# An odd tile and a half tile made as one product in SBUF, the half tile's low part on GpSimd

## The edit

The odd tile and the half tile become one product of 1024 elements per partition, written to SBUF (ztile has two halves now). ScalarE rounds the half tile from there instead of from PSUM. Its low part is formed by GpSimd, at the start of each layer, in place, on partitions 0 to 63, and the high part stays on 64 to 127; the weights are arranged to match. TensorE's two matmuls of the half tile come after place 5 instead of place 2. The tile `half` is gone: the two fold additions write in place.

```diff
-HALF_AT = 2
+HALF_AT = 5
...
-        ztile = sb("ztile", [128, N])
+        ztile = sb("ztile", [128, 2, N])
...
 # GpSimd
+            def low_half(s, layer):
+                pool.wait_ge(half_high, 2 * s + layer + 1)
+                pool.tensor_tensor(zlast[0:H, :], ztile[0:H, 1, :], zlast[0:H, :].bitcast(FP32),
+                                   ALU.subtract).then_inc(half_low, 1)
...
                 for layer in range(2):
                     done = 0
+                    low_half(s, layer)
                     for o in range(XPAIRS):
...
 # ScalarE
-                act.wait_ge(half_ready, 2 * s + layer + 1)
+                act.wait_ge(tile_ready, 2 * s + layer + 1)
                 wait_past(act, half_done, 2 * s + layer)
-                act.activation(zlast[:, :], zp[:, 0, :], ACT.Copy).then_inc(half_high, 1)
+                act.activation(zlast[:, :], ztile[:, 1, :], ACT.Copy).then_inc(half_high, 1)
...
 # VectorE
                 if grp.kind == "T":
                     wait_past(dve, main_done, grp.tile_free)
-                    dve.tensor_tensor(ztile[:, :], xb[:, T1 - 2, :], h[:, :], ALU.mult).then_inc(tile_ready, 1)
-                    wait_past(dve, vector_low, len(places("V")) * s + sum(place[0] < grp.layer for place in places("V")))
-                    dve.tensor_tensor(zp[:, 0, :], xb[:, T1 - 1, :], h[:, :], ALU.mult).then_inc(half_ready, 1)
+                    wait_past(dve, half_low, 2 * s + grp.layer)
+                    dve.tensor_tensor(ztile[:, :, :], x, wide, ALU.mult).then_inc(tile_ready, 1)
...
                 elif grp.kind == "V":
                     wait_past(dve, vector_low, grp.vector_done - 1)
-                    dve.wait_ge(half_low, 2 * s + grp.layer + 1)
                     dve.tensor_tensor(zp[:, :, :], x, wide, ALU.mult).then_inc(full_ready, 1)
...
-            def low_half(s, layer):
-                dve.wait_ge(half_high, 2 * s + layer + 1)
-                dve.tensor_tensor(zlast[H:128, :], zp[H:128, 0, :], zlast[H:128, :].bitcast(FP32),
-                                  ALU.subtract).then_inc(half_low, 1)
...
                     product(h, s, grp)
-                    if o == 1:
-                        low_half(s, layer)
...
 # TensorE
-                    ins = pe.matmul(bank, wtile_sb[:, grp.layer, :], ztile[:, :], start=True, stop=False)
+                    ins = pe.matmul(bank, wtile_sb[:, grp.layer, :], ztile[:, 0, :], start=True, stop=False)
```

More of the change, by code:

```diff
@@ L157, in build @@
         sum2 = sb("sum2", [128, N])
-        half = sb("half", [128, 2, N // 2])
         feat = sb("feat", [128, 2, BT])
@@ L194, in build @@
         tile_ready = sem("tile_ready")
-        half_ready = sem("half_ready")
         full_ready = sem("full_ready")
@@ L442, in fold @@
                 pool.wait_ge(done, ADDS * (bt + 1))
-                pool.tensor_tensor(half[:, i, :], total[:, 0:N // 2], total[:, N // 2:N], ALU.add).then_inc(folded, 1)
+                pool.tensor_tensor(total[:, 0:N // 2], total[:, 0:N // 2], total[:, N // 2:N], ALU.add).then_inc(folded, 1)
                 wait_past(pool, top_sum[0], bt)
                 pool.wait_ge(folded, 4 * bt + 2 * i + 1)
-                pool.tensor_tensor(feat[:, i, :], half[:, i, 0:BT], half[:, i, BT:2 * BT], ALU.add).then_inc(folded, 1)
+                pool.tensor_tensor(feat[:, i, :], total[:, 0:BT], total[:, BT:2 * BT], ALU.add).then_inc(folded, 1)
             def low_part(grp):
@@ L748, in _ @@
             dve.wait_ge(w_split, 1)
-            dve.tensor_tensor(wlast_low[0:H, :, :], wlast_sb[0:H, :, :], wlast_high[0:H, :, :].bitcast(FP32),
+            dve.tensor_tensor(wlast_low[H:128, :, :], wlast_sb[H:128, :, :], wlast_high[H:128, :, :].bitcast(FP32),
                               ALU.subtract).then_inc(w_split, 1)
-            dve.tensor_copy(wlast_low[H:128, :, :],
-                            dense_sb[H:128, 0:2 * L].rearrange("p (t l) -> p t l", l=L)).then_inc(w_split, 1)
+            dve.memset(wlast_low[0:H, :, :].bitcast(FP32), 0.0).then_inc(w_split, 1)
             for i in range(len(SPLIT)):
@@ L778, in _ @@
             dve.wait_ge(folded, 4 * (NBT - 1))
-            dve.tensor_tensor(half[:, 1, :], sum2[:, 0:N // 2], sum2[:, N // 2:N], ALU.add).then_inc(last_folded, 1)
+            dve.tensor_tensor(sum2[:, 0:N // 2], sum2[:, 0:N // 2], sum2[:, N // 2:N], ALU.add).then_inc(last_folded, 1)
             dve.wait_ge(last_folded, 2)
             dve.wait_ge(top_sum[0], NBT - 1)
-            dve.tensor_tensor(feat[:, 1, :], half[:, 1, 0:BT], half[:, 1, BT:2 * BT], ALU.add).then_inc(last_folded, 1)
+            dve.tensor_tensor(feat[:, 1, :], sum2[:, 0:BT], sum2[:, BT:2 * BT], ALU.add).then_inc(last_folded, 1)
         @block.tensor
```

## The program it belongs to

```python
e = jnp.stack([tbl_0[ids[:, 0]], ..., tbl_38[ids[:, 38]]], axis=1)      # 1024 x 39 x 16
h = x                                                                   # x = e
for i, (W, b) in enumerate(zip(Ws, bs)):
    z = jnp.einsum('bfd,bgd->bfgd', x, h)
    cur = jax.nn.relu(jnp.einsum('bfgd,fgl->bld', z, Wr) + b[None, :, None])
    if i != n - 1:
        h, direct = cur[:, :L // 2], cur[:, L // 2:]                    # 64 and 64 channels
    else:
        direct = cur
    outs.append(direct)
z = jnp.concatenate(outs, axis=1).sum(-1)                               # over the 16 values
# z and dense_ctx then pass three dense layers: 272 -> 512 -> 256 -> 1
```

## Where the time went without the edit

| what | value |
|---|---|
| profiled execution, its own time | 1316.41 us |
| span of its trace | 1314.6 us |
| TensorE matmul busy | 1211.5 us (92%) |
| TensorE weight load busy | 787.2 us (60%) |
| VectorE busy | 1160.6 us (88%) |
| GpSimd busy | 980.6 us (75%) |
| ScalarE busy | 710.3 us (54%) |
| granted TensorE clock | 9 tenths or more in nearly every slice |
| gathers on GpSimd (x312) | 296.4 us busy, 950 ns each, 97.0 us idle before them |
| chain that ended last, by engine | PE 33%, DVE 24%, issue 21%, ACT 11%, POOL 8% |

### One profiled run, no edit

One profiled execution on the slowest core, in us unless ns is written; L12 is line 12 of the kernel. 1 busy time (PEld: TensorE's weight loads), 2 busy tenths in 40 slices (PEclk: granted clock), 3 DMA queues, 4 the chain that ended last, 5 costly groups with the idle time before them and its releaser, 6 DMA issues.

```text
span 1314.6 us, 15880 instructions
## 1 busy us (share of the span) xinstructions
PE 1211.5 (92%) x4412; PEld 787.2 (60%) x4412; DVE 1160.6 (88%) x1097; ACT 710.3 (54%) x877; POOL 980.6 (75%) x649
## 2 busy tenths in 40 slices
PE   0289899999999999999999999999999999999997
PEld 0246566666666655666666666666656666666665
DVE  3179899998999999999999999999999999999995
ACT  0145655556555565556555566555555665555553
POOL 7678778977888768886788778887689865664563
PEclk9999899999999999999999999999999999999998
DMA  6166655555665545566555556655456664555540
GB/s 168 43 232 207 230 189 199 181 172 185 230 231 190 191 150 191 198 230 229 173 195 172 179 202 230 229 168 198 153 185 219 231 230 165 197 176 180 196 160 1
DMA packets 116267, 245.97 MB, mean 187 GB/s; under 512 B 11314, under 2 KB 23587, under 8 KB 112260
## 3 DMA queue, kind: packets, MB, share of 16 engines
q1 hardware_dynamic: 99364, 238.40, 51.4%
q0 software_dynamic: 9984, 2.58, 2.5%
q10 hardware_dynamic: 6880, 4.53, 1.3%
HBM read 232.68 MB, written 12.78 MB: 187 GB/s over the span
## 4 chain that ended last, share of the span: by engine, by line
PE 33%; DVE 24%; issue 21%; ACT 11%; POOL 8%; DVEq 1%; DMA 1%; ACTq 1%; POOLq 0%
PE acc L824 11%; DVE zfull L703 10%; PE acc L818 10%; PE acc L835 8%; POOL emb L428 6%; ACT zhigh L556 5%; DVE zlow L715 5%; DVE zp L707 3%; ACT h L565 3%; DVE zlast L721 3%; DVE zp L700 3%; PE acc L806 2%; POOL zlow_pool L451 2%; ACT dir L565 1%; DVE ztile L698 1%
## 5 line engine op out<-in xcount | busy, mean ns | idle before, releaser
L451 POOL TENSOR_TENSOR zlow_pool<-zfull,zhigh 128x1024 fp32r<-128x1024 f32 x256 | 609.3, 2398 | 220.1 <-ACT zhigh L556 219.3
L824 PE MATMUL acc<-zhigh,whigh 128*128 128x512 f32 x896 | 391.3, 437 | 39.8 <-ACT zhigh L556 39.0
L428 POOL DMA_INDIRECT emb<-in_tbl,idx x312 | 296.4, 950 | 97.0 <-issue 87.2
L824 PE MATMUL acc<-zhigh,wlow 128*128 128x512 f32 x896 | 354.3, 395 | 0.0
L703 DVE TENSOR_TENSOR zfull<-xb,h 128x1024 f32<-128x1024 f32 x256 | 305.9, 1216 | 2.0
L556 ACT ACTIVATE zhigh<-zfull 128x1024 fp32r<-128x1024 f32 x256 | 270.9, 1058 | 62.1 <-DVE zfull L703 49.4
L556 ACT ACTIVATE zhigh<-zp 128x1024 fp32r<-128x1024 f32 x192 | 196.4, 1023 | 199.7 <-DVE zp L707 172.0
L715 DVE TENSOR_TENSOR zlow<-zp,zhigh 128x1024 fp32r<-128x1024 f32 x192 | 234.2, 1220 | 31.2 <-ACT zhigh L556 30.8
L824 PEld LDWEIGHTS acc<-zhigh,whigh 128*128 128x128 f32 x896 | 170.0, 190 | 131.2 <-ACT zhigh L556 91.0
L707 DVE TENSOR_TENSOR zp<-xb,h 128x1024 f32<-128x1024 f32 x192 | 235.9, 1229 | 12.0
L818 PE MATMUL acc<-z,w_sb 128*128 128x512 f32 x512 | 240.3, 592 | 0.0
(11 more groups left out here) (86 smaller groups left out, 757.9 us busy)
## 6 DMA issues: line engine op xcount, KB each, us to landing
xb<-x_dram SPq DMA_DIRECT2D x128, 1024.0 KB, 5.9
z<-x_dram SPq DMA_DIRECT2D x31, 1792.0 KB, 9.5
xb<-x_dram SPq DMA_DIRECT2D x32, 768.0 KB, 4.3
x_dram<-xdup SPq DMA_DIRECT2D x32, 390.0 KB
xb<-x_dram SPq DMA_DIRECT2D x64, 128.0 KB, 4.4
emb<-in_tbl,idx POOLq DMA_INDIRECT x312, 2.4
xb<-in_w ACTq DMA_DIRECT2D x14, 128.0 KB, 5.0
wt_sb<-in_wt ACTq DMA_DIRECT2D x2, 512.0 KB, 4.5
```

What stands on the lines that cost most here:

```text
L428: pool.indirect_dma_start(out=emb[:, f * D:(f + 1) * D], out_offset=None, in_=tables[f], in_offset=bass.IndirectOffsetOnAxis(ap=idx[:, f:f ...
L451: pool.tensor_tensor(zlow_pool[:, grp.low_slot, :, :], zfull[:, grp.pool_slot, :, :], zhigh[:, grp.slot, :, :].bitcast(FP32), ALU.subtract ...
L824: ins = pe.matmul(bank, part[:, k, i, :], zhigh[:, grp.slot, i, :], start=False, stop=False)
```

## Measured

Faster: a run takes 0.96% less time than it did.

The changed kernel takes 1302.62 us (median of 4 runs, 1301.86 to 1303.36), the kernel before 1315.26 us (4 runs, 1314.41 to 1315.99). The ratio is 0.9904, with a 95% interval from 0.9887 to 0.9921: 12.6 us faster, where 31 us had been forecast. The time lies in the forecast's range (1263 to 1307 us), 18 us above its middle value of 1285 us.

The account below looks back on a forecast made before the run. VectorE and TensorE were taken to share the pace in the chunk loop, with GpSimd nearly full in gathering chunks. About 20 x 0.65 plus 12 x 1.5 us made 31 us of gain: 1285 us, range 1263 to 1307.

Parts of the forecast that it names:

- three VectorE instructions become one: In each of 64 layers, VectorE drops 682, 689 and 695 ns and adds 1216 ns: 0.85 us less, 54 us in all.
- GpSimd's new subtraction: GpSimd gets a subtraction of 512 columns per layer, about 1.29 us, 82 us in all, against 220 us idle on average.
- the chunks with many gathers keep half of the gain: Three gathering chunks of a tile, GpSimd about 38 us against 38.4 us: half the gain kept, about 20 x 0.65 us.
- Lateness of GpSimd: Slower case, chance 0.10: GpSimd falls 1.3 us behind per layer, 20 gathering chunks grow about 0.8 us each, ending at 1330 us.
- the twelve other chunks: Chunks with 6 gathers and the last six with none keep the whole gain, counted as 12 x 1.5 us.
- The 91 us that weight loads waited: TensorE's wait for rounded products, 91.0 us, taken as the most that TensorE can give back.
- the later half pass: TensorE's half-tile matmuls, moved later in the layer, were forecast to cost nothing.

## Review

### Why the direction was right and the size was not

The batch runs in tiles 0 to 7 of 128 rows, each in four chunks; each chunk passes both layers that the change touches. The forecast was 31 us (1285 us), the measured gain 12.6 us (1302.6 us).

- **That three VectorE instructions become one and the kernel gets faster: right.** By its instructions' times VectorE has 0.85 us less per layer, and its busy time fell from 1160.6 to 1100.4 us. TensorE's weight loads waited 91.0 us for rounded products before and wait 36.8 us now. Three of the four chunks of a tile became 1.1 to 1.7 us shorter (means of tiles 1 to 5).

- **That GpSimd's new subtraction costs 1.29 us per layer: right.** It measured 1287 ns with 64 partitions. VectorE needs 677 ns for the same subtraction. The Trainium skill, page "GPSIMD Engine Reference", section "Elementwise — side-by-side cycle accounting", gives a factor of 1.96 for a longer fp32 operation with two inputs; the two traces here give 1.90, and agree.

- **That the chunks with many gathers keep half of the gain, 0.65 us each: wrong, and this is the step that failed.** The prediction set GpSimd's load in a gathering chunk, about 38 us, against a chunk of 38.4 us, took it that this fits if barely, and left the folds out. The load isn't even. The last chunk of a tile and the first of the next have, beside 22 gathers at 1.25 us, the last sums and the two folds (0.74 and 0.46 us each time). GpSimd carries its lateness from layer to layer, and at the first low part of the new tile it reaches TensorE: that part ends 11.1 us behind the chunk's start instead of 9.0 us. TensorE waits there (2.5 us in tile 3; in the whole span its matmuls wait 18.8 us for GpSimd's low parts, before not at all), and the chunk grows from 38.9 to 41.7 us. Lateness of GpSimd was written down as the way in which the kernel could get slower, but for 20 chunks with 0.8 us each; it is six chunks with 2.9 us each on average. Together they lost 17.6 us where 3.9 us of gain had been counted, 21.5 us apart, which is more than the whole shortfall of 18 us. The other gathering chunks, where the low parts come in time, gain 1.1 and 1.7 us, more than the 0.65 us forecast.

- **The main cause of the small gain is GpSimd's added time in and ahead of the first chunks of tiles 1 to 6.** With the subtraction cut to 64 of its 512 columns, from 1287 to 326 ns, and nothing else changed, the kernel took 1279.6 us instead of 1302.6, 36.5 us less than before the change and more than the forecast, and these chunks 38.7 to 39.7 us. With the subtraction whole and three gathers moved from just ahead of these chunks to their end and the next chunk they took 37.2 to 38.7 us, the kernel 1292.8 us (one unexplained standstill of GpSimd of 9.9 us included). With the subtraction behind the first low part of a layer instead of ahead of it nothing was gained (1303.5 us), for it then missed a gap in which GpSimd had been idle. With the subtraction on VectorE, and the common product and the later matmuls kept, these chunks took 38.3 to 39.2 us, as before the change, and the kernel 1300.3 us: what moving it to GpSimd gained in three chunks was lost in the first.

- **A half-clock stretch follows TensorE's wait for GpSimd in the first chunk, in five of the six tiles.** The granted clock is 0.96 over a stretch of 40 us in the first chunk of tiles 1, 2, 3, 5 and 6, and was 1.00 in the same stretches before. 4% of 40 us times two is about 3 us at 1.2 GHz instead of 2.4 GHz, and there matmuls of 512 columns stand 0.43 us apart and not 0.23. In tile 3 it followed 2.5 us of idle TensorE. In tile 4 TensorE idled as long (2.55 us) and the clock stayed at 1.00. Its first chunk grew by 1.6 us (38.84 to 40.44 us), those of the other tiles by 2.9 to 3.4 us, so the clock costs about 1.3 to 1.8 us of the growth where it falls. The Trainium skill, page "TensorE: Matmul & The Clock Gate", section "Terms", puts the penalty at the throttled time multiplied by one minus the clock ratio, here an estimate of 1.6 us for 3.2 us at half clock; the trace agrees.

- **That the twelve other chunks, with six gathers or none, have the whole gain, 1.5 us each: too high by about a quarter.** The second chunks of tiles 1 to 5, with six gathers, gained 1.1 us on average. The last six have none; the first five of these gained 1.4 and 1.8 us (end of tile 6) and 1.0, 1.1 and 0.1 us (tile 7), 1.1 us on average. The prediction had itself counted 1.3 us for such a chunk and then put 1.5 into its sum; with 1.3 the sum is about 29 us and not 31. In the last six TensorE was busy for 38.7 to 40.0 us of every 40 us before, and for all of them after, so it had about that much to give (the last chunk of tile 6, with 1.8 us, gained somewhat more). The 91 us that weight loads waited overstated it: a weight load can wait while the matmuls ahead of it still run (the matmuls' own wait for rounded products was 39.0 us). With 1.4 us of matmuls per chunk left out the chunks of tile 7 fell by 0.7 to 1.4 us, and with 1.1 us of VectorE work left out by at most 0.2 us.

- **That the later half pass costs nothing: borne out by what was run.** With the subtraction on VectorE and the matmuls in the later place no chunk of tiles 1 to 7 was longer than before by more than 0.2 us. The place alone was not changed back.

### What to carry to other kernels

Before work goes to an engine with idle time, add up what that engine does layer by layer in its heaviest stretch, and carry the lateness over from one layer to the next; an average over the loop or over a chunk hides the one layer where everything meets. Idle time just ahead of an instruction that waits for its input can be filled, and the same work one place later may be fully paid for. To see what a faster feeder can bring, take the idle time of the matmuls (39.0 us here; the run with most of GpSimd's subtraction left out gained 36.5 us) and not that of the weight loads (91.0 us).

### What the runs showed of the hardware

- A subtraction on 64 partitions costs GpSimd as much per column as an addition on 128: 1287 ns against 1291 ns for 512 columns. From 512 to 64 columns it fell to 326 ns, so about 0.19 us of it are fixed (an estimate from these two widths: 961 ns for 448 columns, 2.15 ns each).
- An idle stretch of TensorE of only 2.5 us was followed by about 3 us at half clock in five of six tiles; in the sixth (2.55 us idle) the clock did not fall. In the run with the subtraction behind the first low part, the wait of 1.55 us in tile 3 was followed by matmuls 0.43 us apart too (granted clock 0.96 over the 40 us), while in tile 4 the clock stayed at 1.00.
- GpSimd once stood still for 9.9 us between two gathers, with nothing in the profile that released it, in a kernel that differs from the changed one only in the distribution of its gathers.
